# Recurrence of layer 0: norms of the neighbouring tiles issued between the gates of a tile, with two h buffers and norm rows in PSUM

**Trace summary.** The page is one execution under the profiler, slowest core; times in us unless marked ns, Lnnn a source line. Parts: engine busy times, 40 slices in busy tenths (PEclk is TensorE's granted clock), DMA queues, the critical chain, the costliest instruction groups (busy, mean ns, idle before and its releaser), DMA issues.

```text
span 1741.7 us, 14727 instructions; the slowest of 8 cores (1729.6 to 1741.7 us)
## 1 busy us (share of the span) xinstructions
PE 1107.9 (64%) x4548; PEld 441.9 (25%) x4548; DVE 928.9 (53%) x1262; ACT 558.7 (32%) x890; POOL 198.2 (11%) x112
## 2 busy tenths in 40 slices
PE   1096178065075108999999999925657755754954
PEld 0041033021021003444444444412213212221421
DVE  0132652754357555533534431287578588587763
ACT  2036245256155402121222212302421531623423
POOL 1502700802500000000000000001000110110110
PEclk7597589567576557999999999967768866877978
DMA  9910212410021264311311324210000100100101
GB/s 224 207 29 0 73 73 84 157 73 1 24 97 48 97 217 133 109 49 37 97 61 61 98 67 90 49 49 1 0 1 1 49 1 0 49 1 0 49 1 48
DMA packets 25755, 109.01 MB, mean 63 GB/s; under 512 B 2000, under 2 KB 2128, under 8 KB 23376
## 3 DMA queue, kind: packets, MB, share of 16 engines
q1 hardware_dynamic: 20656, 88.15, 14.9%
q0 software_dynamic: 5024, 19.92, 6.8%
HBM read 117.51 MB, written 10.49 MB: 73 GB/s over the span
## 4 chain that ended last, share of the span: by engine, by line
PE 42%; DVE 23%; issue 12%; ACT 11%; DMA 9%; POOL 3%; DVEq 0%; SPq 0%; ACTq 0%; POOLq 0%
PE PS L575 13%; PE PS L591 12%; DMA STA<-WFC 3%; DVE XB L643 3%; PE PS L408 3%; ACT SQC L247 3%; PE PS L761 3%; DMA STB<-WFC 2%; ACT SQQ L249 2%; PE PS L797 2%; DVE MX L295 2%; DVE ALF L726 2%; PE PS L258 2%; DMA STB<-WPR 2%; PE PS L463 2%
## 5 line engine op out<-in xcount | busy, mean ns | idle before, releaser
L258 PE MATMUL PS<-SQC,ONES 128*128 128x512 bf16 x160 | 83.6, 523 | 238.5 <-ACT SQQ L249 222.1
L575 PE MATMUL PS<-XB,FCW 128*128 128x512 bf16 x1024 | 226.3, 382 | 1.9 <-DVE PRW L346 1.9
L591 PE MATMUL PS<-HM,PRW 128*128 128x512 bf16 x1024 | 223.9, 379 | 1.1 <-DVE PRW L346 1.1
L579 ACT ACTIVATE HM<-PS,SM,QS 128x512 bf16<-128x512 f32 x128 | 99.8, 780 | 356.6 <-PE PS L575 356.6
L595 DVE SCALAR_TENSOR_TENSOR X<-PS,QS,X 128x512 f32<-128x512 f32 x128 | 93.2, 748 | 159.4 <-PE PS L591 159.3
L575 PEld LDWEIGHTS PS<-XB,FCW 128*128 128x128 bf16 x1024 | 99.9, 98 | 126.7 <-issue 9.7
L591 PEld LDWEIGHTS PS<-HM,PRW 128*128 128x128 bf16 x1024 | 99.5, 98 | 123.8 <-issue 5.4
L463 PE MATMUL PS<-XB,WZB 128*128 128x512 bf16 x256 | 71.9, 432 | 91.7 <-POOL XB L447 68.3
L687 PE MATMUL PS<-XB,WKB 128*128 128x512 bf16 x256 | 67.8, 413 | 95.7 <-DVE XB L643 95.7
L247 ACT ACTIVATE SQC<-X 128x512 bf16<-128x512 f32 x128 | 79.5, 623 | 139.7 <-DVE X L765 66.3
L761 PE MATMUL PS<-XB,WOB 128*128 128x512 bf16 x256 | 64.4, 418 | 74.6 <-POOL XB L751 74.6
(11 more groups left out here) (108 smaller groups left out, 1686.5 us busy)
## 6 DMA issues: line engine op xcount, KB each, us to landing
STG<-WFC SPq DMA_DIRECT2D x32, 512.0 KB, 3.6
STB<-WPR SPq DMA_DIRECT2D x16, 1024.0 KB, 5.7
STG<-WPR SPq DMA_DIRECT2D x32, 512.0 KB, 3.9
STB<-WFC SPq DMA_DIRECT2D x10, 1024.0 KB, 6.1
X<-XT SPq DMA_DIRECT2D x8, 1024.0 KB, 14.4
YT<-X SPq DMA_DIRECT2D x8, 1024.0 KB, 3.9
STA<-WFC SPq DMA_DIRECT2D x6, 1024.0 KB, 17.0
WZB<-WZ POOLq DMA_DIRECT2D x1, 2048.0 KB, 30.6
```

The costliest lines, as they stand in the source:

```text
L258: te.matmul(pb.ap(st.bs), ONES[:], SQC[i][:], start=(kk == 0), stop=(kk == KT - 1))
L575: ins = te.matmul(pb.ap(b), FCW[q % 2][:, kk, m * P:(m + 1) * P], XB[t][:, kk, :], start=(kk == 0), stop=(kk == KT - 1))
L579: e = S.done(se.activation(HM[i][:, m, :], pb.ap(b), AF.Gelu, bias=SM[:, 88 + 8 * q + m:89 + 8 * q + m], scale=QS[:, 0:1]))
L591: ins = te.matmul(pb.ap(b), PRW[q % 2][:, kk, m * P:(m + 1) * P], HM[i][:, kk, :], start=(kk == 0), stop=(kk == KT - 1))
```

**Timings so far.**

| what | value |
|---|---|
| time, median of 3 runs | 1746.6 us (1744.38 to 1754.24) |
| the profiled execution's own time | 1742.77 us |
| its span, slowest core | 1741.7 us (cores 1729.6 to 1741.7) |
| TensorE (PE) busy | 1107.9 us, 64% |
| VectorE (DVE) busy | 928.9 us, 53% |
| ScalarE (ACT) busy | 558.7 us, 32% |
| GpSimd (POOL) busy | 198.2 us, 11% |
| chain that ended last | PE 42%, DVE 23%, issue 12%, ACT 11%, DMA 9% |

**Computes.**

```python
def layer0_attn(x, Wz, bz, Wh, bh, gamma, beta):     # x is layernorm(x_in)
    k = x @ Wz + bz
    log_coeffs = -softplus(k);  log_z = -softplus(-k)
    log_values = log_z + log_g(x @ Wh + bh)
    a = cumsum(log_coeffs, axis=1)
    h = exp(a + cumlogsumexp(log_values - a, axis=1)) # a first-order recurrence over time
    return layernorm(h) * gamma + beta + x
def layer0_ffn(x, ...):                              # 1024 -> 4096 -> 1024
    fake_quant(w): scale = max(abs(w)) / 127; round(w / scale) * scale
    h = gelu(x @ fake_quant(W_fc).T + b_fc + 2 * (x @ A_fc.T) @ B_fc.T)
    return h @ fake_quant(W_proj).T + b_proj + 2 * (h @ A_proj.T) @ B_proj.T
x = x + layer0_attn(layernorm(x))
x = x + layer0_ffn(layernorm(x))
x = x + layer1_attn(layernorm(x))                    # time mixing, WKV scan, output product
x = x + tanh(layernorm(x) @ weight @ aux1 @ aux2 + bias)
```

**Patch.** Tile t's gates now run in a loop of eight steps, and each step also issues a part of other work, by tables: the statistics, norm and residual of tile t-1, LN1 of tile t+1, `comp_step`s, weight scans and quantization. The scan of tile t writes `H[t % 2]`. Norm rows of h and of the residual stay in two PSUM pairs (banks 4 to 7), and VectorE reads them from there; the other four banks serve all else until the feed-forward block. Gamma and beta are applied by VectorE's three-operand instruction instead of ScalarE. LN1 of tile 0 is done by VectorE instead of GpSimd; the gate weights are loaded in halves, and the other weight loads are issued after LN1 of tile 0. The weight scan reads 64 chunks of 512 KB through four buffers (two in tile 2, then other two) instead of 32 of 1 MB through two. A fifth round of steps does the norms of the last tile between the first products of the feed-forward block for tiles 0 and 1, and quantizes W_proj's first block.

```diff
--- before
+++ after
...
-    H = at("H", oHB, [P, KT, N], F32)
+    H = [at("H%d" % i, o, [P, KT, N], F32) for i, o in ((0, oHB), (1, oWB + 16 * KB))]
...
+    pb.add(0, 1, 2, 3)
+    pairs = ((4, 5), (6, 7))
+    pair_free = [(), ()]
...
-    wz_tok = cast_load("wz", WZb[:], WZ)
-    wh_tok = cast_load("wh", WHb[:], WH)
-    a1_tok = cast_load("a1", A1b[:], A1T)
-    a2_tok = cast_load("a2", A2b[:], A2I)
-    w1_tok = cast_load("w1", W1b[:], W1T)
-    x_in[1, 0] = load("x10", X[1][:, 0:4, :], XT[:, 1, 0:4, :])
+    wz_tok = []
+    wh_tok = []
+    for h in range(2):
+        hs = slice(h * N, (h + 1) * N)
+        wz_tok.append(cast_load("wz%d" % h, WZb[:, :, hs], WZ[:, :, hs]))
+        wh_tok.append(cast_load("wh%d" % h, WHb[:, :, hs], WH[:, :, hs]))
+    x_in[1, 0] = load("x10", X[1][:, 0:4, :], XT[:, 1, 0:4, :], wz_tok[0])
...
+    def rows_pa(st):
+        act_set(LNEXP)
+        S.need(st.tok, sqt_free[0])
+        b = S.done(se.activation(SQT[:], pb.ap(st.bs), AF.Square))
+        V.need(b)
+        st.var = V.done(ve.tensor_sub(pb.ap(st.bq), pb.ap(st.bq), SQT[:]))
+        sqt_free[0] = st.var
+    def rows_pb(st):
+        act_set(LNEXP)
+        S.need(st.var)
+        c = S.done(se.activation(pb.ap(st.bq), pb.ap(st.bq), AF.Ln, bias=SM[:, 120:121]))
+        S.need(c)
+        return S.done(se.activation(pb.ap(st.bq), pb.ap(st.bq), AF.Exp, scale=-0.5))
...
+    p1_bufs = [("stx%d" % i, STX[i][:], None) for i in range(4)]
+    p1_wait = []
+    p1_next = [0]
...
+    def p1_reduce():
+        if not p1_wait:
+            return
+        c, name, ap_, d = p1_wait.pop(0)
+        V.need(d, const_tok)
+        col = c % 32
+        r = V.done(ve.tensor_reduce(MX[:, col:col + 1], ap_, AX.X, OP.max, apply_absolute_value=True))
+        p1_last[name] = r
+        if name not in p1_off:
+            p1_bufs.append((name, ap_, r))
+            p1_load()
...
+            x_in[2, 0] = load("x20", X[2][:, 0:4, :], XT[:, 2, 0:4, :], t_)
+            x_in[2, 1] = load("x21", X[2][:, 4:8, :], XT[:, 2, 4:8, :])
...
+    def h_sub(t):
+        h = H[t % 2]
+        st = sth[t]
+        V.need(st.tok, car_tok[0])
+        for hs in HALF:
+            st.sub = V.done(ve.tensor_sub(h[:, hs, :], h[:, hs, :], bc(pb.ap(st.bs), 4)))
+    def h_scale(t, rt):
+        h = H[t % 2]
+        st = sth[t]
+        V.need(st.sub, rt)
         for m in range(KT):
-            sc[m] = gates(t, m)
-            if t < 2:
-                comp_step()
-                comp_step()
+            st.mul = V.done(ve.scalar_tensor_tensor(h[:, m, :], h[:, m, :], SM[:, 16 + m:17 + m],
+                                                    pb.ap(st.bq), OP.mult, OP.mult))
+        pair_free[t % 2] = (st.mul,)
...
+    def h_add(t):
+        h = H[t % 2]
+        V.need(sth[t].mul)
         for m in range(KT):
-            stat_one(sth, m, H[:, m, :], sc[m])
-        if t + 1 < NT:
-            rt = ln1_stats(t + 1)
-            ln1_norm(t + 1, rt)
-        layer0(t, sth, sc[KT - 1])
-    while fill_list:
-        fill(1)
+            V.need(y_tok[t, m // 2])
+            x1_tok[t, m] = V.done(ve.scalar_tensor_tensor(X[t][:, m, :], h[:, m, :], SM[:, 24 + m:25 + m],
+                                                          X[t][:, m, :], OP.add, OP.add))
+    def x1_sub(t):
+        h = H[t % 2]
+        st = st2[t]
+        V.need(st.tok, x1_tok[t, KT - 1])
+        for hs in HALF:
+            st.sub = V.done(ve.tensor_sub(h[:, hs, :], X[t][:, hs, :], bc(pb.ap(st.bs), 4)))
+        sub2_tok[t] = st.sub
+    def x1_scale(t, rt):
+        h = H[t % 2]
+        st = st2[t]
+        V.need(st.sub, rt)
+        for hs in HALF:
+            xh_tok[t] = V.done(ve.tensor_mul(XB[t][:, hs, :], h[:, hs, :], bc(pb.ap(st.bq), 4)))
+        pair_free[t % 2] = (xh_tok[t],)
+        h_free[t % 2] = (xh_tok[t],)
...
+    st = Stats(pair=1)
+    for kk in range(KT):
+        stat_one(st, kk, X[0][:, kk, :], x_in[0, kk // 4], sq=("S" if kk % 2 else "G"))
+    rows_pa(st)
+    V.need(st.tok, x_in[0, 0], x_in[0, 1])
+    for hs in HALF:
+        a = V.done(ve.tensor_sub(H[0][:, hs, :], X[0][:, hs, :], bc(pb.ap(st.bs), 4)))
+    rt = rows_pb(st)
+    V.need(a, rt)
+    for j, hs in enumerate(HALF):
+        b = V.done(ve.tensor_mul(XB[0][:, hs, :], H[0][:, hs, :], bc(pb.ap(st.bq), 4)))
+        xn_tok[0, 2 * j] = xn_tok[0, 2 * j + 1] = b
+    pair_free[1] = (b,)
+    for j in range(4):
+        js = slice(2 * j, 2 * j + 2)
+        G.need(xn_tok[0, j])
+        y_tok[0, j] = G.done(ge.tensor_add(X[0][:, js, :], X[0][:, js, :], XB[0][:, js, :]))
+    a1_tok = cast_load("a1", A1b[:], A1T)
+    a2_tok = cast_load("a2", A2b[:], A2I)
+    w1_tok = cast_load("w1", W1b[:], W1T)
+    Y.need(wh_tok[1])
+    p1_load()
...
+    LN1_AT = {0: {0: (1, range(0, 4)), 1: (1, range(4, 8))},
+              1: {4: (2, range(0, 4)), 5: (2, range(4, 8))},
+              2: {3: (3, range(0, 4)), 4: (3, range(4, 8))}}
+    ROW1_AT = {0: 1, 1: 5, 2: 4}
+    HS_LATE = {6: range(0, 4), 7: range(4, 7)}
+    HS_SOON = {3: range(0, 2), 4: range(2, 4), 5: range(4, 5), 6: range(5, 6), 7: range(6, 7)}
+    HS_AT = {0: HS_SOON, 1: HS_LATE, 2: HS_LATE, 3: HS_SOON}
+    COMP = {1: (0, 0, 6, 10, 0, 0, 4, 4), 2: (4, 4, 0, 0, 0, 0, 0, 0)}
+    FILL = {0: (0, 0, 1, 1, 1, 1, 2, 2), 1: (3, 2, 3, 6, 6, 0, 2, 2),
+            2: (3, 2, 3, 4, 0, 0, 0, 0), 3: (0, 0, 0, 3, 4, 3, 4, 9)}
+    QFC = {2: (0, 0, 0, 0, 0, 1, 2, 2), 3: (1, 1, 1, 0, 0, 0, 0, 0)}
+    QPR = {4: (0, 0, 0, 2, 3, 1, 1, 1)}
+    FCG = (3, 3, 3, 2, 2, 1, 1, 1)
...
+    def step(t, m):
+        u = t - 1
+        if t < NT:
+            if m + 1 < KT:
+                gate_front(t, m + 1)
+            elif t + 1 < NT:
+                gate_front(t + 1, 0)
+            gate_back(t, m)
+        else:
+            for _ in range(FCG[m]):
+                fc_group(*fcg.pop(0))
+        if u >= 0:
+            if m == 0:
+                h_stats(u, (7,))
+                rows_pa(sth[u])
+                h_sub(u)
+                rt1["h"] = rows_pb(sth[u])
+            if m == 1:
+                h_scale(u, rt1["h"])
+            if m == 2:
+                h_add(u)
+                x1_stats(u, range(0, 2))
+            if m == 3:
+                x1_stats(u, range(2, 5))
+            if m == 4:
+                x1_stats(u, range(5, 8))
+            if m == 5:
+                rows_pa(st2[u])
+                x1_sub(u)
+                rt1["x"] = rows_pb(st2[u])
+            if m == 6:
+                x1_scale(u, rt1["x"])
+        if t in LN1_AT and m in LN1_AT[t]:
+            ln1_stats(*LN1_AT[t][m])
+        if ROW1_AT.get(t) == m:
+            r = rows(st1[t + 1])
+            if t == 1:
+                p1_retire("stx0", "stx1")
+            if t == 2:
+                p1_retire("stx2", "stx3")
+            ln1_norm(t + 1, r)
+        if t < NT and m in HS_AT[t]:
+            h_stats(t, HS_AT[t][m])
+        for _ in range(COMP.get(t, NONE)[m]):
+            comp_step()
+        for _ in range(FILL.get(t, NONE)[m]):
+            p1_reduce()
+        for _ in range(QFC.get(t, NONE)[m]):
+            q_fc(0, qn["fc"], wc_out["tok"])
+            qn["fc"] += 1
+        for _ in range(QPR.get(t, NONE)[m]):
+            q_pr(0, qn["pr"], zh_tok[0])
+            qn["pr"] += 1
+        if t == 3 and m == 1:
+            p1_add("tmp", TMP[:].rearrange("p a n -> p (a n)"), y_tok[3, 3])
+            p1_add("mr", MR[:], y_tok[3, 3])
+        if t < NT and m == KT - 1:
+            V.need(sc[t, m])
+            car_tok[0] = V.done(ve.tensor_copy(CAR[:, 0:8], H[t % 2][:, :, N - 1]))
+    gate_front(0, 0)
+    for t in range(NT):
+        for m in range(KT):
+            step(t, m)
...
+    for m in range(KT):
+        step(NT, m)
...
         for t in range(NT):
-            fc(q, t)
+            if q > 0 or t >= 2:
+                fc(q, t)
             if t == 0 and q > 0:
                 pr(q - 1, 3)
-            if q == 0 or t > 0:
+            if (q == 0 and t >= 2) or (q > 0 and t > 0):
                 quant_step(3)
-            if t > 0:
+            if t > 0 and (q > 0 or t >= 2):
                 pr(q, t - 1)
-                quant_step(3)
+                quant_step(4 if q == 0 else 3)
+            if q == 0 and t == 1:
+                pr(0, 0)
+                quant_step(2)
```

More of the change, by code:

```diff
@@ L67, in __init__, with add @@
         self.ps = ps
-        self.i = 0
-        self.free = [()] * 8
+        self.q = []
+    def add(self, *banks):
+        for b in banks:
+            self.q.append((b, ()))
     def take(self, T_):
[L72 to L76, removed]
+        b, toks = self.q.pop(0)
+        T_.need(*toks)
         return b
@@ L254, in stat_one @@
             Tq.need(const_tok)
-            st.bs = pb.take(Tq)
-            st.bq = pb.take(Tq)
+            if st.pair is None:
+                st.bs = pb.take(Tq)
+                st.bq = pb.take(Tq)
+            else:
+                Tq.need(*pair_free[st.pair])
         Tq.need(c, q)
```

(163 more changed lines are left out.)

145 lines of the change are left out of this document (49 added, 96 removed).

**Outcome.** Faster: a run takes 8.0% less time than it did.

| | before | after |
|---|---|---|
| time, median | 1745.5 us | 1607.6 us (1605.4 to 1610.4) |
| ratio | | 0.9201, 95% interval 0.9166 to 0.9235 |
| span of the profiled execution, slowest core | 1741.7 us | 1605.2 us |
| first gates start (in the chain of waits) | 88.3 us | 39.8 us |
| last norm of layer 0 ends | 610.6 us | 543.3 us |

What follows compares the result with a forecast made beforehand. The prediction took order, not any engine, to bound the kernel: 1746.6 us, less 250 saved before the first product with W_proj, plus 10 given back for quantization, about 1507 us, in a range of 1445 to 1565.

Steps and rivals of the forecast that it cites:

- What bounds the kernel is order, not any engine: First 650 us: VectorE works 296 us, TensorE 275, ScalarE 244.5, each under half; neighbouring tiles' work was to fill the gaps.
- The first gates at about 50 us: Start of layer 0: fewer loads in front and LN1 off GpSimd bring the first gates from 88.3 to about 50 us.
- 320 us of VectorE at about 80% busy are 400 us: From first gates to first product with W_proj, reached at about 450 us instead of 699.5: 250 us saved.
- 9 us of LN1 of tile 0: Work VectorE gains within its 320 us: four half-tile operations at 2.3 us each.
- the causes named: Stalls expected behind the first gates: in-order queues, four shared PSUM banks, blocks of ten background products, two scan buffers in tile 3.
- The contention with GpSimd stays: VectorE's subtraction of h: 3.3 us on average against 2.3 for others its size, read as contention with GpSimd that remains.
- I give back 10 us: Feed-forward block: 10 us lost for quantization, which has fewer products to hide behind in the first quarter.
- Layer 1 untouched: After the TensorE-bound feed-forward block: layer 1 does not change, so the saving should reach the end.

**Why the prediction had the direction and the place right and the size wrong.**

**Main cause of the outcome.** The kernel is 138 us (8.0%) faster because the recurrence's idle time took up work that had stood alone in front of it and behind it. By the two traces, 84.5 us are gone behind the last norm: there the kernel before finished the weight scan, quantized W_proj's first block and began the feed-forward products (88.9 us), and the changed kernel goes on after 4.4 us. 48.5 us are gone in front of the first gates (88.3 to 39.8 us). The recurrence between shrank by 18.8 us only, but now does that work as well: VectorE is busy 320 us in it instead of 265. That the tail (the work behind the last norm) is worth this much was read from traces, not isolated by a run; a run fits it: with LN1 and the scan moved among the gates of the old kernel, its last norm ended at 546.1 us for 543.3 in the changed kernel, 90.8 us remained behind it, and it was 80 us slower than the changed one.

**What made the room.** The stretches between two tiles' gates held LN1 of the next tile and the scan's reductions, with their waits for loads. Moving LN1 alone among the gates of the kernel before gained about 30 us, moving the scan alone about 45, both about 60. Issuing the norms of tile t-1 between the gates of tile t, the part after which the change is named, carries little: with the norms put back in one block in front of the gates the kernel took 1616.0 us for 1607.6, and a norm block took 33 to 34 us there. So spreading the norms over eight steps is not what most of the gain needs. What the second h buffer, the rows in PSUM, gamma and beta on VectorE and the smaller scan chunks are worth was not tested; that run keeps all of them.

**"What bounds the kernel is order, not any engine": right.** No engine was busy for half of the first 650 us before, and with nearly the same work the first product with W_proj came 152 us earlier.

**"The first gates at about 50 us": right, with 39.8 us.** But an earlier start is worth only what follows it at once: in the kernel before, with LN1 and the scan moved, gates at 44.3 us instead of 86.6 gained only 12 to 16 us. The background products behind the first gates then waited 25.5 us for their weights, and the lead of 42.4 us was down to 17.0 behind this wait and at the last norm. The changed kernel issues those products a tile later.

**"320 us of VectorE at about 80% busy are 400 us": here the prediction failed.** The 320 us came out (323.7), in part by luck: they count 9 us of LN1 of tile 0 that ran before the first gates, and not the some 16 us that the scans took longer beside GpSimd. The share was 64%, which gives 508 us; the 80% had been worked out from no row. 80 us of stalls were allowed for, and 184 came. Of the causes named, queues in order and blocks of background products are borne out by runs, the few scan buffers only by waits in the traces, and the four PSUM banks by nothing here. Of the 108 us that the stretch took longer than forecast, runs account for 51:

- Queues whose head waits for another engine, 29 us. The loads of X2 stood in SyncE's queue, waiting for background products, ahead of scan chunks, and VectorE lost 38.9 us at once; TensorE stood twice, 14.5 and 18.4 us, before the product that spreads a weight scale. With the loads issued by ScalarE the time fell about 10 us (within the uncertainty), with the product issued where it is used 18, with both 29. The waits were longer than their price: without the wait of 38.9 us, for one, the gates waited there for a block of background products.
- Blocks of up to ten background products ahead of the gates on TensorE, at most 23 us: leaving out seven of eight matmuls of each product, with both edits in, gave 1556.2 us instead of 1579.0.

The other 57 us are not settled. In that last run VectorE still waited 44 us for scan chunks (18.3 + 10.7 + 8.1 + 7.2), in tiles where two or four buffers of 512 KB circulate; a run without these loads was not made.

**"The contention with GpSimd stays": it stayed, but not in the place forecast.** The subtraction of h lost it (3.27 to 2.28 us on average); the scans of the gates got it (1.28 us alone, up to 3.19 beside GpSimd). Two things changed for the subtraction: GpSimd's LN1 no longer runs beside it, and its second input now lies in PSUM. Which of them did it is not separated, but operations of the second norm that read PSUM did run beside GpSimd's LN1 and took 2.3 us too.

**"I give back 10 us" in the feed-forward block: 15.1 us, about right.** About 10 of them lie up to 660 us, in and right behind the first quarter, as forecast: three blocks of 64 products run at a lower granted clock (together 5.8 us more), TensorE waits twice 0.7 us for quantized blocks, and quantization has 2.8 us more of small products in it. The rest lies in the third quarter, where TensorE waits 4.8 us for a quantized block (1.1 before) and the 16 products behind it take 5.3 us instead of 3.6. Two of the three blocks are these windows, at an average between the clock's two levels; right before them TensorE had waited 2.4 and 0.7 us for quantized weights. Before, such a block took 13.9 us at the full 2.4 GHz (1.00):

```profile
547.67:564.10 16.43, 16.43 (x65) 6.74 (x66) 5.26 (x7) 0.69 (x2) 0.00 (x0) 0.85 0.16 49
...
596.84:612.50 15.66, 15.66 (x65) 6.60 (x66) 7.23 (x11) 5.45 (x7) 0.00 (x0) 0.89 0.45 134
```

**Layer 1 untouched: right,** 560.7 us for 560.6.

**What to carry to other kernels.**

Before pipelining the main chain across tiles, look for what stands alone at its ends and for side work that sits in its middle: here moving LN1 and the scan out of the middle gained about 60 us in a run of its own, the work behind the last norm was 84.5 us by the traces, and spreading the norms gave about 9. When work of five in-order queues is merged, budget the idle time from dependencies at queue heads, not from busy shares: look at each queue for an instruction that waits for another engine while work that others need stands behind it, and issue it as late as its first use, or on a queue that waits for the same thing anyway. And price a wait by removing it: a 39 us wait was worth about 10.

**What the runs showed of the hardware.**

VectorE's scan of 512 columns, with both inputs in SBUF, took 1.22 to 1.28 us when GpSimd was idle and up to 3.19 us beside GpSimd's LN1 operations of 2.3 to 3.1 us; the first VectorE operation of each gate group, which has one of its inputs in PSUM, took 0.72 to 0.75 us throughout. The Trainium skill, page "SBUF — State Buffer", section "SBUF: two separate sides", says that VectorE and GpSimd share one pair of ports as an exclusive lock, taken by a VectorE operation with two SBUF inputs against a GpSimd operation that reads SBUF, and that the loser waits for the whole instruction: the trace agrees, with an added 1.9 us. The two-input operations of 2048 columns with a norm row in PSUM took 2.26 to 2.28 us in every group, also beside GpSimd's LN1. Here are a scan and such an operation (two in a row, 4.45 us together), with GpSimd's operations of that time below:

```profile
217.16 3.19 DVE L546 TENSOR_TENSOR_SCAN H<-CG,CAR,SG 128x512 f32<-128x512 f32 x1
220.27 4.45 DVE L613 TENSOR_TENSOR XB<-H,PS 128x2048 bf16<-128x2048 f32 x2
```

```profile
216.77 2.50 POOL L496 TENSOR_TENSOR XB<-TMP,RS 128x1024 bf16<-128x1024 f32 x1 [0.27 <-POOL TMP L492]
219.75 2.75 POOL L492 TENSOR_TENSOR TMP<-X,MU 128x1024 f32<-128x1024 f32 x1 [0.48 <-POOL XB L496]
```

Loads issued from ScalarE instead of SyncE gained, if anything, by what no longer stood behind them. The Trainium skill, page "DMA: Bandwidth & Descriptors", section "Issuing engines are not separate DMA queues", says that loads from several issuing engines run on the same 16 DMA engines and that only issuing time is saved. What was saved here is not the time of issuing itself: SyncE's queue stood for 33.7 us at the loads of X2, with scan chunks behind them, and with these loads on ScalarE the kernel took 8 to 12 us less, within the uncertainty of the two.
